# A slot table made by twenty bf16 products of three small digits in a two-layer graph network

## What was changed

The source is split in two digits (base 128), the target's place is centred, so that all three values are whole numbers small enough for bf16. The one-hots and the digits are bf16; each of the 20 products has 180 columns in place of 120. `digits` is laid out for TensorE, so that VectorE writes it with a stride. The table is put together by four operations in place of three. The low half of weight 0 comes behind the table, that of weight 1 behind the first sums.

```diff
-            pairs = sb("pairs", [EP, 2, W, EJ], F32, at)
+            digits = sb("digits", [EP, EJ, 3, W], BF16, at)
...
-                pick = sb("pick", [EP, EJ, 2, SLOTS], F32, at)
+                pick = sb("pick", [EP, EJ, 2, SLOTS], BF16, at)
...
                         step(dve.tensor_scalar(empty[:, :], p_slots[:, 0:W], 0.0, ABSENT, ALU.is_equal, ALU.mult))
-                        step(dve.scalar_tensor_tensor(to_src, p_slots[:, 0:W], -1.0, empty[:, :], ALU.add, ALU.add))
-                        return dve.tensor_scalar(to_col, p_slots[:, W:2 * W], -1.0, None, ALU.add)
+                        step(dve.scalar_tensor_tensor(base[:, :], p_slots[:, 0:W], 128.0, empty[:, :], ALU.mult, ALU.add))
+                        step(dve.scalar_tensor_tensor(to_src, p_slots[:, W:2 * W], -128.0, base[:, :], ALU.add, ALU.add))
+                        return dve.scalar_tensor_tensor(to_col, p_slots[:, 2 * W:3 * W], BN / 2, empty[:, :], ALU.add, ALU.add)
...
                     fma(prt, qidx, -float(P), dstf)
+                    floor_div(src_hi, rank, srcf, 128, 127 / 2)
+                    fma(src_lo, src_hi, -128.0, srcf)
                     dve.wait_ge(x_in, 16)
...
-                    for i, value in enumerate((srcf, col)):
+                    for i, (value, plus) in enumerate(((src_hi, 1.0), (src_lo, 0.0), (col, -BN / 2))):
                         link(dve.scalar_tensor_tensor(
-                            pairs[:, i, :, :], value[:, :].unsqueeze(1).to_broadcast([EP, W, EJ]), 1.0,
-                            hot[:, :, :], ALU.add, ALU.mult))
+                            digits[:, :, i, :].rearrange("p i w -> p w i"), value[:, :].unsqueeze(1).to_broadcast([EP, W, EJ]),
+                            plus, hot[:, :, :], ALU.add, ALU.mult))
                     choose()
...
                     dve.tensor_copy(rounds_sb[:, :], top[:, 1:2]).then_inc(rounds_ready, 1)
-                    low_part(dve, 0)
                     table(1, slots, link).then_inc(slots_ready, 1)
                     dve.sem_inc(evacuated, 1)
+                    low_part(dve, 0)
                     transposed(0, 0)
...
                     dve.sem_inc(tables_done, 1)
-                    low_part(dve, 1)
                     stats(0)
                     rows.split_on_vector(dve, 0)
                     summed(0, 0, 0)
+                    low_part(dve, 1)
                     summed(0, 0, 1)
...
-                            mm = pe.matmul(p_slots[:, 0:2 * W], pick[:, i, :, :].rearrange("p a s -> p (a s)"),
-                                           pairs[:, :, :, i].rearrange("p a w -> p (a w)"),
+                            mm = pe.matmul(p_slots, pick[:, i, :, :].rearrange("p a s -> p (a s)"),
+                                           digits[:, i, :, :].rearrange("p a w -> p (a w)"),
                                            start=(i == 0), stop=(i == EJ - 1))
```

More of the change, by code:

```diff
@@ L123, in build_program @@
             sb("relation_0_w1", [128, KC, D], F32, at)
-            pairs = sb("pairs", [EP, 2, W, EJ], F32, at)
+            digits = sb("digits", [EP, EJ, 3, W], BF16, at)
             hot = sb("hot", [EP, W, EJ], BF16, at)
             more_slots = sb("more_slots", [128, 2, W], I32, at)
-            empty = sb("empty", [128, W], F32, at)
+            empty, base = sb("empty", [128, W], F32, at), sb("base", [128, W], F32, at)
             iota_s = sb("iota_s", [EP, SLOTS], F32, at)
@@ L417, in build_program @@
                 sb("before_xr", [128, D + 8], F32, at)
-                srcf, dstf, typef, blk, col, bucket = (
-                    sb(n, [EP, EJ], F32, at) for n in ("srcf", "dstf", "typef", "blk", "col", "bucket"))
+                srcf, dstf, typef, blk, col, bucket, src_hi, src_lo = (
+                    sb(n, [EP, EJ], F32, at) for n in ("srcf", "dstf", "typef", "blk", "col", "bucket", "src_hi", "src_lo"))
                 ints, iota_w = sb("ints", [EP, 3, EJ], I32, at), sb("iota_w", [EP, W], F32, at)
@@ L438, in build_program @@
             u_bank = [*sum_bank, *hid_bank]
-            p_rank, p_cols, p_count, p_slots = (out_bank[i][:, k:k + n] for i, k, n in ((0, 0, W), (1, 0, 64), (0, 64, W), (1, 128, 2 * W)))
+            p_rank, p_cols, p_count, p_slots = (out_bank[i][:, k:k + n] for i, k, n in ((0, 0, W), (1, 0, 64), (0, 64, W), (1, 128, 3 * W)))
             p_bias, p_fuse, p_deg = hid_bank, out_bank[2:], sum_bank[0]
@@ L624, in store_rounds @@
                             with pool.Fori(0, rounds) as k:
-                                pool.wait_ge(slots_out, 4 * (k + 1))
+                                pool.wait_ge(slots_out, 5 * (k + 1))
                                 pool.dma_start(slots_dram[k], more_slots[:, :, :]).then_inc(slots_stored, 16)
@@ L1182, in _ @@
                         with dve.Fori(0, rounds) as k:
-                            inner = Chain(dve, slots_out, 4 * k).link
+                            inner = Chain(dve, slots_out, 5 * k).link
                             inner(dve.tensor_scalar(rank[:, :], rank[:, :], float(SLOTS), None, ALU.subtract))
```

## The computation

```python
h = relu(layernorm(x))
x_src = h[src]
out = h @ W_self + b_self
for r in range(3):
    mask = (edge_type == r)[:, None]
    agg = segment_sum(x_src * mask, dst, num_segments=n)   # rows of edges, added at their target
    out = out + relu((h + agg) @ W1[r] + b1[r]) @ W2[r] + b2[r]
x = x + out
h = relu(layernorm(x))
# normalised graph convolution over the edges and self loops, then W_gcn, b_gcn, W_dense, b_dense
x = x + gcn(h)
```

## The kernel as it stood

| | us |
|---|---|
| time, median of 3 | 1917.72 (1917.10 to 1918.14) |
| the profiled execution's own time | 1918.46 |
| its span | 1916.9 |
| TensorE busy | 1873.1 (98%) |
| VectorE busy | 1466.1 (76%) |
| ScalarE busy | 793.4 (41%) |
| GpSimd busy | 372.5 (19%) |
| mean granted TensorE clock | 0.993 |

### Its profile

One profiled execution on the slowest core, in us unless ns is written; L12 is line 12 of the kernel. 1 busy time (PEld: TensorE's weight loads), 2 busy tenths in 40 slices (PEclk: granted clock), 3 DMA queues, 4 the chain that ended last, 5 costly groups with the idle time before them and its releaser, 6 DMA issues.

```text
span 1916.9 us, 26757 instructions
## 1 busy us (share of the span) xinstructions
PE 1873.1 (98%) x8276; PEld 1542.0 (80%) x8276; DVE 1466.1 (76%) x2934; ACT 793.4 (41%) x1348; POOL 372.5 (19%) x421
## 2 busy tenths in 40 slices
PE   7889999999999999999999999999999999899999
PEld 5678888888888888888888888888888877688887
DVE  7786777867878678786786877868778686788886
ACT  4435353453534535345353353443434544332322
POOL 1101220211202112021120211202112132322220
PEclk9999999999999999999999999999999999899999
DMA  5300321303213122131230321303213034777883
GB/s 183 119 26 16 110 84 41 112 29 95 91 34 113 51 75 96 28 113 52 73 108 17 114 73 52 117 8 113 75 52 106 8 112 153 247 266 272 302 281 140
DMA packets 130659, 199.36 MB, mean 104 GB/s; under 512 B 8859, under 2 KB 49835, under 8 KB 130256
## 3 DMA queue, kind: packets, MB, share of 16 engines
q1 hardware_dynamic: 120870, 177.45, 27.8%
q0 software_dynamic: 9600, 20.51, 3.5%
q10 hardware_dynamic: 42, 0.02, 0.0%
HBM read 125.45 MB, written 83.46 MB: 109 GB/s over the span
## 4 chain that ended last, share of the span: by engine, by line
PE 88%; DVE 7%; ACT 2%; issue 2%; DMA 1%; SPq 0%; DVEq 0%; POOL 0%; POOLq 0%; ACTq 0%
PE out_bank L283 17%; PE out_bank L285 17%; PE out_bank L284 17%; PE hid_bank L283 10%; PE hid_bank L284 10%; PE hid_bank L285 10%; PE sum_bank L1228 3%; DVE ht L905 1%; PE sum_bank L1357 1%; PE hid_bank L1357 1%; DMA turned<-turned 1%; DVE hid_lo L943 1%; PE out_bank L1386 1%; DVE w_lo L384 0%; ACT hid_bank L746 0%
## 5 line engine op out<-in xcount | busy, mean ns | idle before, releaser
L283 PE MATMUL out_bank<-w_hi,hid_hi 128*128 128x512 f32 x936 | 366.1, 391 | 7.4 <-DVE hid_lo L943 5.2
L283 PE MATMUL hid_bank<-g_hi,w_hi 128*128 128x512 f32 (+1 forms) x960 | 369.6, 385 | 1.4 <-DVE g_lo L935 0.7
L284 PE MATMUL hid_bank<-g_lo,w_hi 128*128 128x512 f32 (+1 forms) x960 | 369.4, 385 | 0.0
L285 PE MATMUL hid_bank<-g_hi,w_lo 128*128 128x512 f32 (+1 forms) x960 | 369.2, 385 | 0.0
L285 PE MATMUL out_bank<-w_hi,hid_lo 128*128 128x512 f32 x936 | 364.4, 389 | 0.0
L284 PE MATMUL out_bank<-w_lo,hid_hi 128*128 128x512 f32 x936 | 364.3, 389 | 0.0
L943 DVE TENSOR_TENSOR hid_lo<-hid_bank,hid_hi 128x512 fp32r<-128x512 f32 x236 | 161.8, 685 | 210.5 <-ACT hid_hi L750 168.9
L746 ACT ACTIVATE hid_bank<-hid_bank,b_col 128x512 f32<-128x512 f32 x240 | 156.9, 654 | 198.8 <-PE hid_bank L285 198.5
L740 ACT ACTIVATE g_hi<-sum_bank 128x512 fp32r<-128x512 f32 x240 | 141.5, 599 | 233.4 <-DVE sum_bank L930 233.4
L905 DVE STREAM_TRANSPOSE ht<-h 32x512 f32<-32x512 f32 x304 | 213.5, 702 | 4.5
L283 PEld LDWEIGHTS out_bank<-w_hi,hid_hi 128*128 128x128 f32 x936 | 175.6, 188 | 49.5 <-DVE hid_lo L943 9.3
(11 more groups left out here) (200 smaller groups left out, 2582.1 us busy)
## 6 DMA issues: line engine op xcount, KB each, us to landing
turned<-turned SPq DMA_DIRECT2D x20, 1024.0 KB, 8.7
h<-in_x SPq DMA_DIRECT2D x19, 1024.0 KB, 5.2
res<-in_x SPq DMA_DIRECT2D x19, 1024.0 KB, 5.4
normed<-hn SPq DMA_DIRECT2D x19, 1024.0 KB, 4.3
mid<-res SPq DMA_DIRECT2D x19, 1024.0 KB, 4.4
turned<-turned SPq DMA_DIRECT2D x76, 256.0 KB, 3.9
res<-mid SPq DMA_DIRECT2D x19, 1024.0 KB, 5.6
out<-res SPq DMA_DIRECT2D x19, 1024.0 KB, 8.9
```

The lines of the kernel that those rows point to most:

```text
L283: pe.matmul(bank, s_hi, m_hi, start=start, stop=False)
L284: pe.matmul(bank, s_hi, m_lo, start=False, stop=False)
L285: return pe.matmul(bank, s_lo, m_hi, start=False, stop=stop)
```

## On the chip

Run time stayed within half a per cent, up by 0.37%.

The changed kernel took 1924.80 us (median of 7, 1923.09 to 1925.71) against 1917.65 us for the kernel before (median of 7, 1916.86 to 1918.76): ratio 1.0037, 95% interval 1.0028 to 1.0046. It became slower by 7.15 us.

The account below looks back on a forecast made before the run. VectorE was taken as the opening's path: with digit arrays at 2.2 us each the table comes 2.9 us earlier, lasting to the end, 1917.7 - 2.9 = 1914.8 us; 8 times in 10 between 1911.8 and 1917.4.

Parts of the forecast that it names:

- What bounds the opening: Opening: first gather hangs on the slot table, VectorE becomes the path, and the table's 2.9 us shift lasts to the end.
- The products: Opening, TensorE: 10.37 us of fp32 passes removed; twenty bf16 products fit behind the picks, only the last five after them.
- The digit arrays: Opening, VectorE: three arrays written with a 360-byte stride, taken at 2.2 us each, table at 30.8, 2.9 us earlier.
- The way to the other side: Digit arrays: strided two-byte writes at 3.4 us each eat the gain and 0.8 more, 1918.5 us; slower had 0.04.
- The moved low halves: Weight 0's 2.28 us half follows the table, ending before the gather's data; the other falls into the 2.60 us wait.
- The colder TensorE: After the opening's change: a colder TensorE may lose a little, unsized, but the rows' chain decides.

## Afterwards

### Why the prediction was wrong

**What bounds the opening: right.** It was said that the first gather hangs on the slot table, that VectorE is the path once TensorE's passes are short, and that a shift of the table lasts to the end. The table came 7.02 us later, the kernel ended 7.15 us later, and in the chain of waits the three digit arrays follow each other without a gap. Where the array alone was rearranged, the table came 1.8 us earlier than in the kernel before, and the time was 2.3 and 2.9 us shorter, so the shift lasts within about 1 us.

**The products: right.** Twenty bf16 products were to run behind the picks, with only the last five after them. They took 3.18 us in place of the 10.37 us of fp32 passes, ended 1.0 us behind the last pick, and VectorE waited 0.19 us for them.

**The digit arrays: wrong, and the main cause.** VectorE writes them with a stride of 360 bytes. They were priced at 2.2 us each, between the 1.41 us of a contiguous array and the 2.57 us of a fp32 reduction that reads as many elements with a stride. Each took 5.4 to 5.5 us. The three exceed their price by 16.4 - 6.6 = 9.8 us, and the forecast of 1914.8 with that is 1924.6; 1924.8 was measured. That it comes so close is partly luck, since two smaller terms, told below, cancel. It is the write with a stride of two-byte values that costs: with the array laid out so that VectorE writes contiguously, the same operations took 1.41 us each and the kernel 1915.81 us; with the array as in the change, but walked through bucket by bucket, so that the stride lies on the reading side, 2.3 us each and the kernel 1915.24 us. Four-byte values written with a stride, in the old kernel with its pairs laid out like the digits, took 2.4 to 2.6 us at a stride of 480 bytes. So neither writing with a stride nor the two-byte type makes 5.5 us by itself; whether the other stride has a part in it stays open.

**The way to the other side: seen, but undersized.** It was said that strided two-byte writes could eat the gain, at 3.4 us each and 1918.5 us, but slower got only 4 chances in 100, and the arrays took 5.4 to 5.5 us. The reduction that set the price differed from the new operation in two things: it read where the new one writes, and its values have four bytes.

The Trainium skill, "Vector Engine (DVE) Microarchitecture Reference", section "5.2 Measured stream behaviour on trn2", puts a destination that hops at every element at 1.71 to 2.51 ns per column, for values of four bytes. The fp32 pairs agree, 2.36 to 2.57 us for 1,200 elements being 2.0 to 2.1 ns each; the bf16 digits at 4.6 ns do not, and for them the measurement decides. The prediction set that figure, as an estimate, beside its price for two-byte values, and both were less than 5.4 us.

**The moved low halves: called neutral, but other engines wait for them.** In the kernel before, VectorE made the low half of weight 0 ahead of the table, while it waited for TensorE, and that of weight 1 ahead of the first rows. It was said that weight 0's half of 2.28 us behind the table ends before the gather's data. It does, but meanwhile GpSimd, which makes that gather, was slower: in the changed kernel the issue of the gather took 2.32 us instead of 1.26, and the rows came 5.80 us after the table instead of 5.11. With the moves alone in the old kernel GpSimd's index copy took 2.04 us instead of 0.44, ending with VectorE's operation, and the rows came 6.80 us after the table. The Trainium skill, "SBUF — State Buffer", section "Who interferes with whom", says that a VectorE instruction with two inputs in SBUF contends with a GpSimd instruction that reads SBUF; the copy agrees, and the longer issue fits a contention of the two but no run here isolates it.

It was said too that weight 1's half falls into the wait of 2.60 us ahead of the second sums. In the kernel before, TensorE worked through 12 other products between the two products of rows, mostly at 1.2 GHz and 0.43 us apart; in the changed kernel they are 0.23 us apart, and the wait is gone: the half was done 1.3 us after the second products of rows, the second sums waited for it, and TensorE then stood idle for 1.27 us, as in each of the four kernels with the moved halves and in neither of the two without. What the moves cost the changed kernel in all is an estimate, since it was not run without them: with the array rearranged it was 19.1 to 19.2 us from the whole table to the products that follow the second sums, and 18.1 us in the old kernel with its fp32 pairs in the new layout and the halves at their old places, so about 1 us; the 0.7 us at the gather and the 1.27 us of idle time make 2. With the moves alone in the old kernel the time was 1919.54 us against 1918.14, and the interval includes no change.

**The colder TensorE: no loss in sum.** A little was to be lost by it. The granted clock was 0.50 from 30 to 40 us and 0.54 from 40 to 50, and the first product of rows started 0.5 us after its rows were ready, since TensorE was still at its early products. But the kernel before has its cold stretch behind the first rows (0.66 from 40 to 50 us). From the first product of rows to the end of the second it took 6.47 us and the changed kernel 4.15. That gain and what the moves and the late start cost nearly cancel: from the whole table to the products behind the second sums it is 19.41 us before and 19.49 after.

### What to carry to other kernels

A layout that suits the reader has its price at the writer: take both from rows, with direction of the stride and width of the value as in the new operation, or treat the price as open and widen the range. Before a wider stride is accepted, look at which side of the operation it can lie on: swapping the two loops of one access pattern was worth 9.6 us here, with the data in the same places. Work that is moved into a wait has to be checked against what made the wait: here the wait of 2.60 us was gone in the changed kernel, and TensorE stood idle for 1.27 us instead. And before a format is changed to make passes cheap, see whether the passes are slow by their format or by their reading: contiguous columns alone took the fp32 passes from 10.37 to 4.72 us.

### What the runs showed of the hardware that was not expected

- VectorE, the same operation on 125 x 1,200 elements: contiguous 1.41 us, for fp32 and for bf16; bf16 read with a stride of 40 bytes 2.3 us; fp32 written with a stride of 480 bytes 2.4 to 2.6 us; bf16 written with a stride of 360 bytes 5.4 to 5.5 us.
- TensorE, 20 bf16 products of 180 columns: contiguous columns 3.18 us, columns 40 bytes apart 6.56 us, both mostly at a granted clock of 0.50. Forty fp32 passes of 120 columns: contiguous 4.72 us at a granted clock of 1.00; 80 bytes apart 10.37 us, at 1.00 throughout as well as with a part at 0.50.
- A GpSimd copy of one value per partition took 0.18 us where VectorE was idle (at 51.84 us in the changed kernel) and 2.04 us beside a VectorE operation of two SBUF inputs, until that one's end.
